# Mixes in pairs, decay products on row halves, and a centring matrix in the last layer of a four-layer kernel

### Which function is being tuned?

```python
xn = _ln(x, ln1_w, ln1_b)
sx = _token_shift(xn, state[:, i1])
xxx = jnp.tanh((xn + sx * maa_x) @ maa_w1).reshape(b, l, 5, 1, EXTRA_MAA)   # EXTRA_MAA = 32
xxx = jnp.matmul(xxx, maa_w2).reshape(b, l, 5, E)                            # E = 256
x5 = xn[:, :, None] + sx[:, :, None] * (maa_stack + xxx)
w = jnp.exp(-jnp.exp(time_decay + jnp.tanh(x5[:, :, 1] @ decay_w1) @ decay_w2))
r = (x5[:, :, 3] @ Wr.T).reshape(b, l, H, S)
k = (x5[:, :, 0] @ Wk.T).reshape(b, l, H, S)
v = (x5[:, :, 2] @ Wv.T).reshape(b, l, H, S)
g = jax.nn.silu(x5[:, :, 4] @ Wg.T)
...                                   # recurrence over the 64 steps gives att
a4 = att.reshape(b, l, H, S)                                                 # H = 32, S = 8
m = jnp.mean(a4, axis=-1, keepdims=True)
var = jnp.mean((a4 - m) ** 2, axis=-1, keepdims=True)
att = ((a4 - m) * jax.lax.rsqrt(var + EPS)).reshape(b, l, E) * gn_w + gn_b
x = x + att * g @ Wo.T
...                                   # a second layer norm and a gated MLP
```

### What does the change do?

- The ten products of the mixes are issued in five pairs. The two of a pair read different quarters of the 128 rows (decay with k, v with r); the fifth mix, g, has its two chunks in one pair, on one quarter. A pair waits for the pair before it to be read by DVE, since there are still two banks. `x5` keeps four mixes in place of two, and the order of the work on PE, DVE and POOL follows the pairs.
- The decay's rank-64 weights are doubled to 128 columns, so its hidden values appear on both row halves; the two products with `decay_w2` then use one half each.
- The group norm's first matrix is identity minus mean. Its product is the centred value itself; ACT squares it from PSUM, and DVE multiplies it from PSUM by the inverse deviation. The subtraction on DVE (`centre`) is gone.
- Two more constant loads are issued (`N_C_CONST` 9 to 11), 128x128 and 64x256 values.

The diff, cut (the head of the first group, in the third layer, is changed in the same way):

```diff
+MIXES = ((0, 0), (1, 0), (0, 1), (1, 1), (2, 0), (3, 0), (2, 1), (3, 1), (4, 0), (4, 1))
+MIXED = {jc: m for m, jc in enumerate(MIXES)}
+X5 = 4
...
+            def mix_pair(n, first):
+                if first == 0:
                     pe.wait_ge(maa_ok, 2 * n + 2)
...
+                else:
+                    pe.wait_ge(mix_ok, NMAA * NC * n + first)
+                for m in (first, first + 1):
+                    j, c = MIXES[m]
+                    i = ORDER[j]
+                    src, row = (w["maa2a"], RMAA * i) if i < 4 else (w["maa2b"], 0)
+                    f = slice(row, row + RMAA)
+                    pe.matmul(ps[:, MIX + m % 2, :], src[f, c * P:(c + 1) * P], maa[f, i // 4, :], start=True, stop=True).then_inc(mix_ps, 1)
...
-                    mm = pe.matmul(ps[0:RDEC, PROJ, :], weight("dec1", k), x5[:, 0, k, :], start=(k == 0), stop=(k == NC - 1))
+                    mm = pe.matmul(ps[:, PROJ, :], weight("dec1", k), x5[:, 0, k, :], start=(k == 0), stop=(k == NC - 1))
...
-                    pe.matmul(ps[:, PROJ + m % 2, :], w["dec2"][0:RDEC, c * P:(c + 1) * P], dec[0:RDEC, :], start=True, stop=True).then_inc(proj_ps, 1)
+                    f = slice(c * RDEC, (c + 1) * RDEC)
+                    pe.matmul(ps[:, PROJ + m % 2, :], w["dec2"][f, c * P:(c + 1) * P], dec[f, :], start=True, stop=True).then_inc(proj_ps, 1)
...
-                    pe.matmul(ps[:, MEAN + c, :], w["head_mean"][:, :], att[:, c, :], start=True, stop=True).then_inc(mean_ps, 1)
+                    pe.matmul(ps[:, MEAN + c, :], w["head_centre"][:, :], att[:, c, :], start=True, stop=True).then_inc(mean_ps, 1)
...
                 if head:
-                    mix(n, 0)
+                    mix_pair(n, 0)
                 if tail:
                     variance(last)
                 if head:
-                    mix(n, 1)
+                    mix_pair(n, 2)
+                    mix_pair(n, 4)
                     decay_rank(n)
-                    mix(n, 2)
+                    mix_pair(n, 6)
                     decay_out(n)
                     project(n, 1, "k")
                 if tail:
                     out_project(last)
                 if head:
-                    mix(n, 3)
+                    mix_pair(n, 8)
                     project(n, 2, "v")
                 if tail:
                     norm_T(1, last)
                 if head:
-                    mix(n, 4)
                     project(n, 3, "r")
...
-                    act.wait_ge(dm_ok, NC * n + c + 1)
-                    act.activation(sqr[:, c, :], att[:, c, :], ACT.Square).then_inc(sqr_ok, 1)
+                    act.wait_ge(mean_ps, NC * n + c + 1)
+                    act.activation(sqr[:, c, :], ps[:, MEAN + c, :], ACT.Square).then_inc(sqr_ok, 1)
...
-            def centre(n):
-                for c in range(NC):
-                    dve.wait_ge(mean_ps, NC * n + c + 1)
-                    dve.tensor_tensor(att[:, c, :], att[:, c, :], ps[:, MEAN + c, :], ALU.subtract).then_inc(dm_ok, 1)
-
...
-                    dve.tensor_tensor(att[:, c, :], att[:, c, :], gn_rstd[:, c, :], ALU.mult).then_inc(nrm_ok, 1)
+                    dve.tensor_tensor(att[:, c, :], ps[:, MEAN + c, :], gn_rstd[:, c, :], ALU.mult).then_inc(nrm_ok, 1)
...
                 if tail:
                     attention(last)
-                    centre(last)
                 if head:
-                    mixed(n, 0)
-                    mixed(n, 1)
+                    mixed(n, 0, 1)
+                    mixed(n, 2, 3)
                 if tail:
                     group_norm(last)
+                if head:
+                    mixed(n, 4, 5)
+                if tail:
                     gated(last)
                 if head:
-                    mixed(n, 2)
+                    mixed(n, 6, 7)
...
                 if tail:
                     residual(last)
                 if head:
-                    mixed(n, 3)
-                    mixed(n, 4)
+                    mixed(n, 8, 9)
```

More of the change, by code:

```diff
@@ L71 @@
 OUTS = 11
+MIXES = ((0, 0), (1, 0), (0, 1), (1, 1), (2, 0), (3, 0), (2, 1), (3, 1), (4, 0), (4, 1))
+MIXED = {jc: m for m, jc in enumerate(MIXES)}
+X5 = 4
 WC = {}
 _at = 0
-for _n, _w in (("maa1", NMAA * RMAA), ("dec1", RDEC), ("r", D), ("k", D), ("v", D), ("g", D), ("o", D),
+for _n, _w in (("maa1", NMAA * RMAA), ("dec1", 2 * RDEC), ("r", D), ("k", D), ("v", D), ("g", D), ("o", D),
                ("fk", D), ("fr", D), ("fv", D)):
@@ L105, in build @@
         sizes_c = {"wc": (NC, WC_COLS), "maa2a": (D,), "maa2b": (D,), "dec2": (D,), "vc": (VC_COLS,), "sel": (RS, P),
-                   "red": (2, Q), "head_ones": (P,), "head_mean": (P,),
+                   "red": (2, Q), "head_ones": (P,), "head_mean": (P,), "head_centre": (P,),
                    "c_x_in": (NP, D), "s0": (NC * RS, GB), "prev": (2, NC, GB)}
@@ L179, in load_c_weights @@
             (w["maa2a"], io["maa2"][0:P, :]), (w["maa2b"][0:RMAA, :], io["maa2"][P:NMAA * RMAA, :]),
-            (w["dec2"][0:RDEC, :], io["dec2"]), (w["sel"], io["sel"]), (w["red"], io["red"]),
-            (w["head_ones"], io["head_ones"]), (w["head_mean"], io["head_mean"])]
+            (w["dec2"][0:RDEC, :], io["dec2"]), (w["dec2"][RDEC:2 * RDEC, :], io["dec2"]), (w["sel"], io["sel"]), (w["red"], io["red"]),
+            (w["head_ones"], io["head_ones"]), (w["head_mean"], io["head_mean"]),
+            (w["head_centre"], io["head_centre"])]
 N_B_CONST = 4
 N_ZERO = 6
-N_C_CONST = 9
+N_C_CONST = 11
 def phase_a(nc, io, ps, w, x_mid, ld_b, ld_set, zero_ok, stored, b_loads, entry):
@@ L1532, in last_mlp_first_head @@
         MLP = (2, 3, 0, 1)
-        PROJ_DONE = (1, 5, 7, 9, 11)
         def wl(n, k, lo, hi):
@@ L1563, in add_bias, with add_x @@
                 pool.tensor_tensor(x_mlp[:, p, :], x_cur[:, p, :], w["rl"][:, slice(*RL["b2"])], ALU.add).then_inc(bias_ok, 1)
-            def add_x(j):
-                for c in range(NC):
-                    pool.wait_ge(mix_ok, j * NC + c + 1)
-                    t = seqs(x5[:, j % 2, c, :])
-                    pool.tensor_tensor(t, t, xn[:, c, :, 1:S + 1], ALU.add).then_inc(x5_ok, 1)
+            def add_x(m):
+                j, c = MIXES[m]
+                pool.wait_ge(mix_ok, m + 1)
+                t = seqs(x5[:, j % X5, c, :])
+                pool.tensor_tensor(t, t, xn[:, c, :, 1:S + 1], ALU.add).then_inc(x5_ok, 1)
             add_bias(NP - 2)
@@ L1574, in _ @@
             add_bias(NP - 1)
-            for j in range(3):
-                add_x(j)
+            for m in range(6):
+                add_x(m)
             pool.wait_ge(next_var_ok, NP)
             pool.tensor_tensor(next_rstd[:, :], next_var[:, :], w["minus_half"][:, :], ALU.pow).then_inc(next_rstd_ok, NP)
-            for j in range(3, NMAA):
-                add_x(j)
+            for m in range(6, len(MIXES)):
+                add_x(m)
         @block.tensor
@@ L1628, in low_rank, with mix_pair @@
                     mm.then_inc(maa_ps, 1)
[L1630 to L1634, removed]
-                    pe.wait_ge(maa_ok, 2)
[L1636 to L1639, removed]
+            def mix_pair(first):
+                if first == 0:
+                    pe.wait_ge(maa_ok, 2)
+                else:
+                    pe.wait_ge(mix_ok, first)
+                for m in (first, first + 1):
+                    j, c = MIXES[m]
+                    i = ORDER[j]
+                    src, row = (w["maa2a"], RMAA * i) if i < 4 else (w["maa2b"], 0)
+                    f = slice(row, row + RMAA)
+                    pe.matmul(ps[:, MIX + m % 2, :], src[f, c * P:(c + 1) * P], maa[f, i // 4, :], start=True, stop=True).then_inc(mix_ps, 1)
             def bank_free(m):
@@ L1650, in decay_rank @@
             def decay_rank():
-                pe.wait_ge(x5_ok, NC)
+                pe.wait_ge(x5_ok, MIXED[0, 1] + 1)
                 for k in range(NC):
-                    mm = pe.matmul(ps[0:RDEC, PROJ, :], wc("dec1", k), x5[:, 0, k, :], start=(k == 0), stop=(k == NC - 1))
+                    mm = pe.matmul(ps[:, PROJ, :], wc("dec1", k), x5[:, 0, k, :], start=(k == 0), stop=(k == NC - 1))
                 mm.then_inc(proj_ps, 1)
@@ L1659, in decay_out @@
                     bank_free(1 + c)
-                    pe.matmul(ps[:, PROJ + (1 + c) % 2, :], w["dec2"][0:RDEC, c * P:(c + 1) * P], dec[0:RDEC, :], start=True, stop=True).then_inc(proj_ps, 1)
+                    f = slice(c * RDEC, (c + 1) * RDEC)
+                    pe.matmul(ps[:, PROJ + (1 + c) % 2, :], w["dec2"][f, c * P:(c + 1) * P], dec[f, :], start=True, stop=True).then_inc(proj_ps, 1)
             def project(j, name):
-                pe.wait_ge(x5_ok, j * NC + NC)
+                pe.wait_ge(x5_ok, MIXED[j, 1] + 1)
                 for c in range(NC):
@@ L1667, in project @@
                     for k in range(NC):
-                        mm = pe.matmul(ps[:, PROJ + m % 2, :], wc(name, k, c * P, (c + 1) * P), x5[:, j % 2, k, :], start=(k == 0), stop=(k == NC - 1))
```

(78 more changed lines are left out.)

2 lines of the change are left out of this document (1 added, 1 removed).

### Where does the old version spend its time?

One profiled execution on the slowest core, in us unless ns is written; L12 is line 12 of the kernel. 1 busy time (PEld: TensorE's weight loads), 2 busy tenths in 40 slices (PEclk: granted clock), 3 DMA queues, 4 the chain that ended last, 5 costly groups with the idle time before them and its releaser, 6 DMA issues. The chain is left out here.

```text
span 1257.4 us, 21172 instructions
## 1 busy us (share of the span) xinstructions
PE 1120.9 (89%) x7808; PEld 697.3 (55%) x7808; DVE 870.8 (69%) x1613; ACT 542.5 (43%) x1004; POOL 426.2 (34%) x387
## 2 busy tenths in 40 slices
PE   6977778899999999999899899898988989989966
PEld 4654656558657667667568567573442533424414
DVE  4875776766866866866866867853468697695764
ACT  4544444463474473474474464541304314314221
POOL 2111353332342342343333432322235354263240
PEclk9988888999999999999999999999999999999988
DMA  7120100001002001102000000300010010000100
GB/s 238 59 89 22 39 1 18 22 2 34 21 0 67 21 33 42 33 17 84 21 17 21 16 17 18 119 7 17 1 34 20 1 38 15 18 18 0 34 0 17
DMA packets 37151, 40.53 MB, mean 32 GB/s; under 512 B 8032, under 2 KB 32608, under 8 KB 36848
## 3 DMA queue, kind: packets, MB, share of 16 engines
q1 hardware_dynamic: 36976, 39.81, 9.9%
q0 software_dynamic: 128, 0.10, 0.0%
HBM read 31.52 MB, written 8.39 MB: 32 GB/s over the span
## 5 line engine op out<-in xcount | busy, mean ns | idle before, releaser
L1325 DVE TENSOR_REDUCE b_neg_max<-head_area 128x16 f32<-128x1024 f32 x64 | 77.8, 1216 | 86.6 <-POOL head_area L760 86.1
L2029 POOL TENSOR_TENSOR c_rs<-c_st,head_area 128x512 f32<-128x512 f32 x64 | 82.1, 1286 | 124.8 <-DVE c_st L2436 124.8
L765 POOL TENSOR_TENSOR b_rstd<-b_var,minus_half 128x1 f32<-128x1 f32 x63 | 34.5, 548 | 256.7 <-DVE b_var L1354 256.7
L1008 PE MATMUL ps<-b_hT_mlp,wl 128*128 128x512 f32 x224 | 108.8, 608 | 8.3 <-ACT b_hT_mlp L1141 7.2
L1176 ACT ACTIVATE head_area<-head_area 128x1024 f32<-128x1024 f32 x64 | 68.0, 1062 | 102.0 <-DVE head_area L1330 101.4
L1022 PE MATMUL ps<-w,b_act_g 128*128 128x256 f32 x448 | 102.8, 382 | 2.0 <-ACT b_act_g L1194 2.0
L760 POOL TENSOR_TENSOR head_area<-head_area,b_self_add 128x1024 f32<-128x1024 f32 x32 | 75.6, 2363 | 81.0 <-DVE head_area L1318 81.0
L760 POOL TENSOR_TENSOR head_area<-head_area,b_cross_add 128x1024 f32<-128x1024 f32 x32 | 75.5, 2359 | 80.6 <-DVE head_area L1318 80.6
L1181 ACT ACTIVATE head_area<-ps 128x512 f32<-128x512 f32 x128 | 70.2, 606 | 63.7 <-PE ps L956 63.6
L1022 PEld LDWEIGHTS ps<-w,b_act_g 128*128 128x128 f32 x448 | 82.9, 190 | 16.9 <-issue 4.6
L841 PE MATMUL ps<-head_area,wl 128*128 128x512 f32 x176 | 85.1, 606 | 2.0 <-SPq L657 2.0
(11 more groups left out here) (252 smaller groups left out, 2362.4 us busy)
## 6 DMA issues: line engine op xcount, KB each, us to landing
b_x_in<-x_mid SPq DMA_DIRECT2D x9, 512.0 KB, 3.9
wl<-in_wl SPq DMA_DIRECT2D x4, 1024.0 KB, 6.9
head_area<-in_ctxT SPq DMA_DIRECT2D x8, 512.0 KB, 3.8
x_mid<-b_x_out SPq DMA_DIRECT2D x8, 512.0 KB, 2.9
area<-in_wc SPq DMA_DIRECT2D x1, 2272.0 KB, 8.1
a_x_in<-in_x SPq DMA_DIRECT2D x16, 128.0 KB, 2.9
a_y_in<-in_ctx SPq DMA_DIRECT2D x16, 128.0 KB, 3.6
w<-in_w SPq DMA_DIRECT2D x2, 1024.0 KB, 9.8
```

What stands on the lines that cost most here:

```text
L1008: mm = pe.matmul(ps[:, YB + j % 2, :], weight("w1", k, j * P, (j + 1) * P), hT_mlp[:, k, :], start=(k == 0), stop=(k == NC - 1))
L1325: dve.tensor_reduce(neg_max[:, k % 2, :], t, AX, ALU.max, negate=True).then_inc(max_ok, 1)
L2029: pool.tensor_tensor(rs[:, i % 4, :], st[:, i % 3, :], rF[:, i // RS, :], ALU.mult).then_inc(rs_ok, 1)
```

### How fast was the old version?

| | |
|---|---|
| time, median of 3 runs (lowest, highest) | 1266.25 us (1261.56, 1270.6) |
| time of the profiled execution; its span | 1259.21 us; 1257.4 us |
| PE busy in the span | 1120.9 us (89%) |
| PEld, DVE, ACT, POOL busy | 697.3, 870.8, 542.5, 426.2 us |
| mean granted TensorE clock | 0.967 of full speed |

### What happened to the run time?

The edit saved 1.2% of the run time.

The changed kernel took 1251.34 us (median of 4 runs, 1248.1 to 1254.03) against 1263.9 us for the kernel before (4 runs, with the profiled execution): a ratio of 0.9877, 95% interval 0.984 to 0.9913. Timed again later in five rounds, the ratio was 0.9866 (0.9833 to 0.9899), 1251.88 against 1269.33 us.

What follows compares the result with a forecast made beforehand. PE works nearly without a gap in a turn, so PE time saved reaches the end as far as DVE, POOL and ACT allow. Three turns 9 us, last tail 1, head 2: 12 us in all, giving 1254 us, range 1247 to 1263.

Steps and rivals of the forecast that it cites:

- the three turns: Last layer's turns: the MLP's first product starts about 3 us earlier in each, 9 us for three.
- the head in the third layer: Head in the third layer's end, where PE is filled by other products: about 2 us saved.
- the last tail: Tail of the last turn: about 1 us saved.
- products on different row quarters and halves overlap on TensorE: Mix pairs and decay products on PE: overlap frees about 0.9 us each, 4.5 us a turn; g pair gains nothing.
- The decay product: Decay's two products on row halves in each turn: expected to overlap, freeing about 0.9 us.
- five savings of 0.9 us a turn: Four mix pairs and the decay product in each turn: about 0.9 us freed in each, 4.5 us a turn.
- The waits: New PE gaps in a turn, third pair for DVE and decay's input for POOL's adds: 1.5 to 2 us.
- The group norm's matrix: Group norm: loses 0.69 us subtraction a chunk, multiply falls 1.15 to 0.69 us, decay's tanh comes about 1.5 us forward.
- The strongest way to slower: Row quarters don't overlap: pairs cost 1.98 us, turn grows about 1 us, to 1270 us; slower by over 1%: 0.04.

### Why was the prediction right?

The forecast was 1254 us, 12 us less than before, with a range of 1247 to 1263 us; measured were 1251.34 us and a ratio of 0.9877 (0.984 to 0.9913), and, timed again, 0.9866, 17.4 us less in the medians. The direction and the mechanism were right. That the size was right too is partly luck. The sum was 9 us from the three turns, 2 us from the head in the third layer and 1 us from the last tail. With the clock at 1.00 the traces give 7 to 8 us, 4.6 us and 0.7 us: the turns were put too large, the head too small, and the errors cancel. What the granted clock adds and takes away was not in the sum at all.

**The main cause: products on different row quarters and halves overlap on TensorE.** The four passes of a mix pair took 1.13 us where they had taken 1.98 us, as forecast (0.9 us freed). With the same order of work, but both products of each pair on one quarter and both decay products on one half, a pair took 1.98 us, the head in the third layer grew by 4.26 us (five overlaps of 0.85 us), and the whole kernel took 1278.12 us against 1270.26 us for the kernel before, a ratio of 1.0067: slower. With the overlap it is 0.9866 to 0.9877, so that without the overlap the whole gain is lost. In a turn at full clock the stretch of TensorE from the group norm's first matrix to the MLP's first product took 34.41 us without the overlap, and 32.62 us with it and with PE's gap before the third pair filled; of the 4.3 us of products that the overlap frees there (five times 0.85 us), 1.8 us come through. The clock fell in the turns of both kernels, and how much of the remaining difference in time is due to the overlap itself was not separated from it.

**The head in the third layer was mis-sized.** It was put at about 2 us. From the MLP's first product for the last group to the first product of the first recurrence, PE's stretch fell from 59.21 to 52.92 us, and with this part of the change alone the kernel took 1262.14 against 1269.33 us (ratio 0.9943, 0.9923 to 0.9962). Here the MLP's products stand between most of the pairs, and PE waits before none of them, so that the five overlaps come through whole: 4.26 us. The new order alone gives 0.34 us (57.52 us with the old head at full clock, 57.18 us with the new order and no overlap). The other 1.7 us are a half clock that the profiled execution of the kernel before had in its head and that of after had not.

**The three turns were put at 9 us; at full clock they bring 7 to 8 us.** The forecast saw 3 us a turn, from a stretch of 34.95 us at full clock. With PE's gap before the third pair filled by two products that nobody reads, the clock stays at 1.00 and the new stretch is 32.62, 32.62 and 32.11 us: 2.3 us less in the second turn, or 2.7 us without the 0.35 us by which the filling delays the pair. In the kernels as they run, the clock moves both sides. In the new turns it fell for 3.4, 13.7 and 3.4 us, just behind the new 1.50 us wait, and the stretches are 33.28, 37.78 and 33.41 us; against the 34.95, 34.95 and 36.83 us of the profile that the forecast was read from, that is 2.3 us for all three. But that profile had been spared the fall in two of its three turns. In the trace of the kernel with the new head alone the same old turns fell all three, and took 38.34, 38.25 and 38.31 us. Against these the new turns gain 10.4 us, and the spans of those two traces, 1263.4 and 1252.2 us, differ by this and 0.8 us of the tail. The kernel before mostly runs slower than in its profile: the profiled execution took 1259.21 us at a mean clock of 0.967, where 17 runs on one chip had a median of 1269.33 us and all but one a mean clock of 0.960 to 0.964. That its turns look the same in those runs is argued, not shown, since none of them was traced.

**The decay product gave nothing in the turns.** It was counted among five savings of 0.9 us a turn. Its two products take 1.13 us in place of 1.98, but the next projection still starts 1.90 us after it, as in the first turn of the kernel after,

```profile
970.99 1.13 PE L2097 MATMUL ps<-head_area,area 64*128 64x512 f32 x4
...
972.89 3.70 PE L2105 MATMUL ps<-head_area,area 128*128 128x512 f32 x8 [0.77 <-ACT head_area L2283]
```

where it started 1.91 us after it before (1058.11 to 1060.02 us): PE now waits 0.77 us for ACT's exponential to free the bank, which before ran beside the second product.

**The waits were right in size, and half right in place.** New PE gaps of 1.5 to 2 us a turn were forecast, before the third pair, for DVE, and before the decay's input, for POOL's adds. The first is 1.50 us in every turn. The second did not come; in its place stands the wait behind the decay product, 0.77 to 0.93 us. Together they are 2.3 to 2.4 us, while old waits went: 0.94 us for the decay's tanh, and 0.3 us of the 1.07 us for the MLP's input.

**The group norm's matrix gave about 1 us a turn, but by another way.** The forecast let it bring the decay's tanh, queued behind the group norm on ACT, 1.5 us forward. In the first turn ACT was indeed free 2.0 us earlier (9.98 us after the group norm's first matrix, 11.96 us before), but the tanh then waited for PE and started 11.66 us after that matrix, against 11.87 us before; at full clock, with the gap filled, it started after 11.01 us. ACT's queue held it before, and the products in front of it on PE hold it now. With the old group norm put back alone the kernel took 1256.52 us, a ratio of 0.9889 (0.9872 to 0.9905), not separable from that of the whole change. But its second turn, at full clock, took 33.67 us against 32.62 us with the gap filled: there the old multiply, 2.27 us for two beside POOL's adds, kept DVE busy, and PE waited another 1.02 us for DVE before the fourth pair. The tail without a next group, forecast at 1 us, gained 12.17 - 11.46 = 0.7 us.

**The strongest way to slower came out near its number, but not by its way.** It said that without the overlap a turn grows by about 1 us, to 1270 us in all. At full clock a turn without it took 34.41 us, 0.5 us less than the 34.95 us before. The kernel was slower than before all the same, by 0.67%. Its trace, of the fastest of its runs (1268.85 us), shows the granted clock falling behind a wait of 0.84 us in two of the three turns, for 10.2 and 13.6 us, which the 1270 us had left out. Why the other runs took 1277.67 to 1280.61 us, at a lower mean clock (0.949 to 0.952 against 0.957), is not shown.

One thing stays open: with the old head put under the new turns PE's stretch there grew by 4.6 us as expected, but the ratio, 0.9871 (0.9847 to 0.9894), shows no loss. Its four runs spread over 8.5 us with the clock, and the head alone, in 12 runs, speaks for the trace.

### What carries over to other kernels?

Two small products on different row quarters, in different PSUM banks, took 1.13 us here in place of 1.98 us on one quarter; put other products between the pairs, as in the third layer's end, and the whole saving can arrive, but put pairs back to back with two banks and DVE can become the wait (1.50 us here). A wait of 1 to 1.5 us on TensorE can cost more than itself when the granted clock falls behind it, so look at the clock by stage, in more than one execution, before you call a stretch "the" time of a kernel. Where such a gap can't be closed with useful work, products that nobody reads may be cheaper than idling: here they took the turn stretch from a mean of 34.8 to 32.5 us.

### What did the runs show of the hardware that was not expected?

- **The clock is one of two levels, and it can fall behind a short wait.** In the second turn of the changed kernel it was 1.00 up to 1048 us and 0.50 from 1052 to 1060 us, behind a wait of 1.50 us of TensorE; with the wait filled by products that nobody reads it was 1.00 throughout. Over all traces it fell in 13 of the 15 turns that had a wait of 0.84 to 1.50 us before the third mix pair, and in none of the three where that wait was filled. With the old group norm put back, the second turn had the same 1.50 us wait and one of 1.02 us, PE was busy for only 2.50 and 2.91 of 4.00 us there, and the clock stayed at 1.00. The Trainium skill, in "TensorE: Matmul & The Clock Gate", What's actually happening, has the same two levels and lets activity release the throttle; by that rule, the trace agrees on the levels and on what the filling did. It puts the lower level down to idleness of TensorE, and there the trace differs, and decides: in the head of the kernel before the clock fell with PE busy all the time, as far as the profile's modelled ends of products tell, behind products on 32 and 64 rows (from the left: stretch in us, its length, PE's busy time and instructions, granted clock, DMA share, GB/s):

```profile
880.00:882.00 2.00, 2.00 (x6) 1.00 0.00 0
882.00:884.00 2.00, 2.00 (x4) 0.81 0.00 0
884.00:886.00 2.00, 2.00 (x4) 0.50 0.02 4
886.00:888.00 2.00, 2.00 (x5) 0.83 0.00 0
```

- **Why the clock is down for 3.4 us in one turn and 13.7 us in the next, with the same instructions, was not settled.** Three traces with the new turns, of which one had another head, showed the same stretches to 0.02 us. But the old turns took 34.95, 34.95 and 36.83 us in one trace and 38.3 us each in another, and the runs of one kernel differ in mean clock (0.960 to 0.970 before), so that the pattern is not fixed by the turn's instructions alone.
- **DVE and POOL slow each other, and the place of the collision moves with the order.** Before, the group norm's two multiplies took 2.53 us beside POOL's adds; after, they read PSUM and took 1.29 us, but the adds then met the gating instead, at 2.80 us for two that had taken 1.37 us, and POOL's two adds took 2.75 us there against 2.31 us elsewhere in the turn (DVE and POOL in the second turn of the kernel after):

```profile
1049.00 1.29 DVE L2470 TENSOR_TENSOR c_att<-ps,c_ff_in 128x512 f32<-128x512 f32 x2 [0.20 <-ACT c_ff_in L2313]
...
1051.55 2.75 POOL L2013 TENSOR_TENSOR head_area<-head_area 128x512 f32<-128x512 f32 x2 [1.02 <-DVE head_area L2418]
...
1052.05 2.80 DVE L2475 SCALAR_TENSOR_TENSOR c_att<-head_area,c_att 128x512 f32<-128x512 f32 x2
```

  And the second norm's shift, which stood beside the adds of the fifth mix before (2.61 us for two), found POOL idle after and took 1.29 us: 1.3 us a turn straight before the MLP's first product, from the order alone. The Trainium skill, in "SBUF — State Buffer", SBUF: two separate sides, says that a DVE operation with two SBUF inputs and a GpSimd operation that reads SBUF lock each other out; by that rule, the trace agrees (about 0.69 us alone, 1.40 us beside an add).
